# Second cross attention: making the first text piece's halves in the image part, and the value weights' rest earlier

## What was changed

GpSimd: the rest of the key weights moves from ahead of the image squares to behind the rest of the fourth image piece; the rest of the first text piece moves from behind the image squares to between the third and the fourth piece's squares; the rest of the value weights moves ahead of the rests of the second and third text piece. ScalarE: the high half of the first text piece moves from behind the image part to just behind the third image piece's root, and no longer waits for the last image keys. The wait ahead of the memset of V4 now names the text rests, which are last. No work is added or taken away.

```diff
@@ -617,25 +617,20 @@
             rest_image(1)
             pool.wait_ge(S("moe_acc"), TT)
             pool.memset(QB4, 0.0).then_inc(S("cleared"), 1)
-            pool.wait_ge(S("wk_hi"), 4)
-            rest(pool, WKS4[1], WK4, WKS4[0]).then_inc(S("wk_split"), 1)
-            for n in range(5):
-                squares_image(n)
-                if n < 3:
-                    rest_image(n + 2)
 
             def rest_text(b, c):
                 pool.wait_ge(S("cols_hi"), plus(b * 3, SPLIT0 + 5 + c + 1))
                 rest(pool, CLO[c], CC[c], CHI[c]).then_inc(S("cols_split"), 1)
 
             def cross(b, first, last):
+                if first:
+                    pool.wait_ge(S("wk_hi"), 5)
+                    rest(pool, WVS4[1], WV4, WVS4[0]).then_inc(S("wk_split"), 1)
                 rest_text(b, 1)
                 rest_text(b, 2)
                 if first:
-                    pool.wait_ge(S("wk_hi"), 5)
-                    rest(pool, WVS4[1], WV4, WVS4[0]).then_inc(S("wk_split"), 1)
                     pool.wait_ge(S("i_vout"), 16 * 9)
-                    pool.wait_ge(S("wk_split"), 5)
+                    pool.wait_ge(S("cols_split"), SPLIT0 + 8)
                     pool.memset(V4[64:65, 10, :], 0.0).then_inc(S("cleared"), 1)
                     pool.wait_ge(S("cleared"), 3)
                 else:
@@ -655,7 +650,15 @@
                 if not last:
                     rest_text(b + 1, 0)
 
-            rest_text(0, 0)
+            for n in range(5):
+                squares_image(n)
+                if n < 3:
+                    rest_image(n + 2)
+                if n == 1:
+                    pool.wait_ge(S("wk_hi"), 4)
+                    rest(pool, WKS4[1], WK4, WKS4[0]).then_inc(S("wk_split"), 1)
+                if n == 2:
+                    rest_text(0, 0)
             cross(0, True, False)
             n0 = chain.n
             per = KC * 2 * 3 - 2 * 3
@@ -914,10 +917,16 @@
             act.wait_ge(S("c_qr"), 1)
             A(RS4[:, 0:512], PS[:, 0, :], ACT.Sqrt, bias=eps6, scale=1.0 / C).then_inc(S("c_qstd"), 1)
 
+            def text_hi(b, c):
+                act.wait_ge(S(f"ld_text{c}"), plus(b * 16, 16))
+                A(CHI[c], CC[c], ACT.Copy).then_inc(S("cols_hi"), 1)
+
             for u, (kind, n, j) in enumerate(IMAGE):
                 w = IW[n]
                 if kind == "K" and n:
                     image_key(u, n, j)
+                if (kind, n, j) == ("V", 3, 0):
+                    text_hi(0, 0)
                 if kind == "K" and n == 0 and j == KC - 1:
                     image_hi(2)
                 if kind == "R":
@@ -929,10 +938,6 @@
                         image_hi(n + 3)
                 if (kind, n, j) == ("K", 4, KC - 1):
                     A(WVS4[0], WV4, ACT.Copy).then_inc(S("wk_hi"), 1)
-
-            def text_hi(b, c):
-                act.wait_ge(S(f"ld_text{c}"), plus(b * 16, 16))
-                A(CHI[c], CC[c], ACT.Copy).then_inc(S("cols_hi"), 1)
 
             def keys_out(b, u):
                 c, j = u // 4, u % 4
@@ -1013,8 +1018,6 @@
                     keys_out(b + 1, 1)
                 spread(3)
 
-            act.wait_ge(S("c_k"), KC * 5)
-            text_hi(0, 0)
             cross(0, True, False)
             with act.Fori(1, B - 1) as b:
                 cross(b, False, False)
```

## The program it belongs to

```python
ctx_img = context[:, :IMG_TOKENS]
ctx_txt = context[:, IMG_TOKENS:]
q = rms_norm(x @ w_q.T + b_q, g_q).reshape(b, -1, HEADS, HEAD_DIM)
k = rms_norm(ctx_txt @ w_k.T + b_k, g_k).reshape(b, -1, HEADS, HEAD_DIM)
v = (ctx_txt @ w_v.T + b_v).reshape(b, -1, HEADS, HEAD_DIM)
k_img = rms_norm(ctx_img @ w_k_img.T + b_k_img, g_k_img).reshape(b, -1, HEADS, HEAD_DIM)
v_img = (ctx_img @ w_v_img.T + b_v_img).reshape(b, -1, HEADS, HEAD_DIM)
img_x = attention(q, k_img, v_img)
txt_x = attention(q, k, v, kv_mask)
out = (txt_x + img_x).reshape(b, -1, DIM)
return out @ w_o.T + b_o
```

## Where the time went without the edit

| | us |
|---|---|
| time, median of 3 runs | 2889.96 (2887.16 to 2892.07) |
| the profiled execution's own time | 2887.32 |
| span of the profiled execution | 2885.5 |
| TensorE matmul busy | 2666.2 (92% of the span) |
| VectorE busy | 1244.9 (43%) |
| ScalarE busy | 1051.5 (36%) |
| GpSimd busy | 793.4 (27%) |

### Its profile

The page is one execution under the profiler, slowest core; times in us unless marked ns, Lnnn a source line. Parts: engine busy times, 40 slices in busy tenths (PEclk is TensorE's granted clock), DMA queues, the critical chain, the costliest instruction groups (busy, mean ns, idle before and its releaser), DMA issues.

```text
span 2885.5 us, 38096 instructions
## 1 busy us (share of the span) xinstructions
PE 2666.2 (92%) x13172; PEld 1951.8 (68%) x13172; DVE 1244.9 (43%) x2535; ACT 1051.5 (36%) x2189; POOL 793.4 (27%) x585
## 2 busy tenths in 40 slices
PE   8999999997689999999799999999999898889696
PEld 5888888874467777767577777777877454435374
DVE  4433333336533333344264464455446263364243
ACT  4555555542311111122253554554455222225111
POOL 2444444430000000035524314403422331152101
PEclk9999999998789999999799999999999987999798
DMA  4222222216333443342111011011011220102322
GB/s 186 89 94 87 93 89 94 94 38 226 129 118 144 175 175 151 125 181 94 64 46 37 25 45 45 15 53 38 29 38 59 110 90 1 58 1 88 146 114 99
DMA packets 62717, 258.52 MB, mean 90 GB/s; under 512 B 7168, under 2 KB 15488, under 8 KB 57104
## 3 DMA queue, kind: packets, MB, share of 16 engines
q1 hardware_dynamic: 60048, 248.65, 23.1%
q0 software_dynamic: 2560, 8.39, 0.9%
HBM read 235.50 MB, written 29.38 MB: 92 GB/s over the span
## 4 chain that ended last, share of the span: by engine, by line
PE 59%; issue 23%; POOL 8%; DVE 6%; ACT 2%; DMA 1%; POOLq 0%; SPq 0%; DVEq 0%; ACTq 0%
PE PS L1793 10%; PE PS L1732 9%; PE PS L1733 8%; PE PS L1734 8%; PE PS L1810 5%; PE PS L1749 5%; POOL ARENA L648 2%; POOL split L133 2%; PE PS L2170 2%; PE PS L2329 2%; POOL ARENA L650 2%; PE PS L1852 1%; DVE ARENA L1695 1%; PE PS L1802 1%; DVE ARENA L1598 1%
## 5 line engine op out<-in xcount | busy, mean ns | idle before, releaser
L133 POOL TENSOR_TENSOR split<-ARENA,split 128x512 fp32r<-128x512 f32 (+2 forms) x241 | 401.9, 1669 | 1322.6 <-ACT split L935 481.5
L1732 PE MATMUL PS<-split 128*128 128x512 f32 (+5 forms) x1716 | 678.5, 395 | 30.4 <-POOL split L133 23.5
L1733 PE MATMUL PS<-split 128*128 128x512 f32 (+5 forms) x1716 | 661.6, 386 | 0.0
L1734 PE MATMUL PS<-split 128*128 128x512 f32 (+5 forms) x1716 | 660.7, 385 | 0.0
L1793 PEld LDWEIGHTS PS<-ARENA 128*128 128x128 f32 x1680 | 318.2, 191 | 129.0 <-issue 97.9
L1732 PEld LDWEIGHTS PS<-split 128*128 128x128 f32 (+3 forms) x1716 | 321.6, 187 | 123.9 <-issue 35.8
L1793 PE MATMUL PS<-ARENA 128*128 x1680 | 393.4, 377 | 0.0
L1733 PEld LDWEIGHTS PS<-split 128*128 128x128 f32 (+3 forms) x1716 | 321.9, 188 | 69.8 <-issue 6.1
L1734 PEld LDWEIGHTS PS<-split 128*128 128x128 f32 (+3 forms) x1716 | 321.5, 187 | 68.1 <-issue 0.9
L747 ACT ACTIVATE XNT<-PS 128x128 f32<-128x128 f32 (+1 forms) x210 | 57.9, 276 | 516.1 <-PE PS L1793 516.1
L1810 PE MATMUL PS<-ARENA,XNT 128*128 (+1 forms) x420 | 214.9, 594 | 0.0
(11 more groups left out here) (312 smaller groups left out, 3696.7 us busy)
## 6 DMA issues: line engine op xcount, KB each, us to landing
ARENA<-in_m0w SPq DMA_DIRECT2D x88, 768.0 KB, 9.5
ARENA<-in_ctx SPq DMA_DIRECT2D x104, 512.0 KB, 3.5
ARENA<-in_m1w SPq DMA_DIRECT2D x24, 768.0 KB, 9.1
ARENA<-in_ctx SPq DMA_DIRECT2D x16, 1024.0 KB, 4.8
sorted_m<-in_zeros SPq DMA_DIRECT2D x2, 3840.0 KB, 25.1
ARENA<-in_ctx SPq DMA_DIRECT2D x8, 640.0 KB, 3.8
ARENA<-sorted_m SPq DMA_DIRECT2D x18, 256.0 KB, 4.4
result_m<-ARENA SPq DMA_DIRECT2D x18, 256.0 KB, 2.0
```

The source lines that it names most:

```text
L133: return eng.tensor_tensor(dst, src, hi.bitcast(F32), ALU.subtract)
L1732: M(out, a[0], b[0], start=start, stop=False)
L1733: M(out, a[0], b[1], start=False, stop=False)
L1734: return M(out, a[1], b[0], start=False, stop=stop)
```

## Forecast, written ahead of the run

TensorE was taken to set the pace, its long gaps all waiting for GpSimd's rests. Savings of 3.3 + 1.5 + 6.2 + 9 = 20 us gave 2870 us, range 2863 to 2877.

## Measured

Change in run time: -0.55%.

| | before | after |
|---|---|---|
| time, median of 5 runs, us | 2889.52 (2887.16 to 2892.07) | 2873.91 (2873.33 to 2876.57) |
| ratio of the times | | 0.9945, 95% interval 0.9934 to 0.9956 |
| the profiled execution's own time, us | 2887.32 | 2876.57 |
| its span, us | 2885.5 | 2874.7 |
| TensorE matmul busy, us | 2666.2 | 2665.3 |

The change saves 15.6 us by these times.

A forecast was written before the change was run, and what follows sets the result against it.

The forecast's parts named there:

- First gap: Image key norm's matmul waits for squares behind the key weights' rest: 3.3 us go, plus about 1.5 us of slower-clock matmuls.
- Second gap: First text keys, idle 9.42 us behind the first text piece's rest, then wait only for VectorE's last image-value copy: 6.2 us saved.
- Third gap: First text values wait 10.83 us for three rests; value weights' rest goes first, some 2 us of waits remain: about 9 us saved.
- The way to slower: GpSimd's 4.5 us rest in the image part delays the fourth piece's squares, TensorE waits: 2897 us; chance of slower 0.02.

The follow-up runs named there:

- the second, 2877.04: The unaltered changed kernel measured again, beside the kernel before on one chip: 2877.04 us against 2888.71 us, ratio 0.9959.

## Afterwards

### Why the prediction was right in time and wrong in its terms

The predicted 2870 us, range 2863 to 2877, held the first measured 2873.91 us and missed the second, 2877.04, by a hair. The forecast was 20 us saved; the times show 15.6 and 11.7 us, and the traces 11.4 us in the stretch of the kernel that the change touches, from the first query matmul to the sum of squares of the first text piece. That the first time fell into the range was in part luck: 2889.52 us less 11.4 is 2878.1, above it. The main cause of what was saved is one part: the value weights' rest placed ahead of the rests of the second and third text piece. Put into the kernel before by itself it shortened that stretch from 153.94 to 143.53 us, 10.4 of the 11.4 us. The main cause of what was missing is VectorE, slowed by the moved rests: with all three rests at other places, where VectorE multiplies nothing, the stretch was 132.09 us and the kernel 2866.88 us against 2889.14 us. That is 21.85 us less in the stretch, near the 20 us of the forecast.

- **First gap, 3.3 us, with 1.5 us of slow matmuls behind it.** With the key weights' rest made later, TensorE was to find the first image piece's squares ready. The mechanism was right. TensorE no longer waits for these squares, and it reached the matmul that sums the second piece's squares 51.46 us after the first query matmul instead of 56.60 us: 5.1 us gained against 4.8 predicted. Most of the gain was lost at once: up to the same matmul of the third piece, TensorE took 27.11 us instead of 23.06. The key weights' rest now runs beside VectorE's multiplications of the second piece's keys, which took 8.06 us instead of 5.81, so TensorE waited 2.08 us for the copies of values that stand behind them in VectorE's list, and the clock fell. With this rest alone put back, the stretch was 2.7 us longer than with the whole change. Where only the value weights' rest had been moved, moving this one too brought 1.15 us (143.53 to 142.38). So the net worth of the move is 1 to 3 us, depending on what else has moved.
- **Second gap, 6.2 us to be saved.** With the first text piece's halves made in the image part, the text keys were to wait for VectorE's copy of the last image values alone. This step failed. It took VectorE's copy of the last image values, at 1401.83 us, as a fixed point, and looked only at whether GpSimd would have the text piece's rest done in time. It had, but the copy came later. Counted from the first query matmul, that copy ended at 108.9 us before (1401.83 less 1292.94) and at 113.0 us after (1408.90 less 1295.94), while the wait ahead of the text keys shrank only from 9.42 to 6.38 us. Two rests did most of it: the text piece's, beside the third piece's multiplications (8.20 instead of 6.05 us, and 1.91 us of wait ahead of the last image keys), and the value weights', beside the fourth piece's (4.86 instead of 2.74 us). With the text piece's halves made behind the image part again, the stretch took 142.38 us, against 142.57 with the whole change: the step was worth nothing. With all three rests off VectorE's multiplications the copy ended 102.5 us after the first query matmul, and the wait ahead of the text keys was 3.61 us.
- **Third gap, 9 us to be saved.** The value weights' rest, made ahead of the other text pieces' rests, was to run while TensorE makes keys, and some 2 us of new waits were to stay. Right, and a little small: 10.4 us by itself. The two new limits that were named, the second text piece's rest and the first squares, are there with 0.90 and 1.00 us.
- **The way to slower** (squares of the fourth image piece late, TensorE waiting for them) did not happen: no matmul that sums image squares waits for GpSimd after the change. The harm of the rest in the image part came through VectorE, whose slowing by GpSimd the prediction left out.

How GpSimd slows VectorE is shown by the durations. A multiplication of keys, which reads keys and reciprocal roots, both in SBUF, takes 0.69 us with GpSimd idle. One that began at 1379.67 us beside a rest of 4.62 us ended 0.54 us after that rest, and so did the first beside each of the other two moved rests (0.54 and 0.55 us after their ends). When the same rests are moved away, the groups return to 5.90, 6.04 and 2.74 us. The reciprocal ahead of them took 3.35 us with a rest beside it and without one. The Trainium skill, "SBUF — State Buffer", section "Who interferes with whom", has the rule: "A DVE instruction with two SBUF inputs contends with a GpSimd instruction that reads SBUF". This case's trace agrees: 3.62 us for the multiplication that met a rest, 0.69 us without.

A wait of TensorE costs more than its own length where the clock falls behind it. After the 2.08 us wait the granted clock was 0.68 of full speed over 3.5 us, where the kernel without that wait shows 1.00, and the piece took 3.88 us longer. Here the matmuls of 512 columns start 0.43 us apart at the lower level, 1.2 GHz, and 0.23 us apart at 2.4 GHz. The Trainium skill, "TensorE: Matmul & The Clock Gate", Part 1, names the same two levels. The three waits for VectorE went from 10.4 to 3.6 us when the rests were moved off its multiplications, and the stretch got 10.5 us shorter.

### What to carry to other kernels

Before you move an operation of GpSimd into a place where GpSimd is idle, look at what VectorE does there: here a long GpSimd operation held up the VectorE multiplications with two inputs in SBUF that started beside it, and all that stands behind them in VectorE's list. Places that cost nothing in these traces were VectorE's reciprocals, its copies out of PSUM (128x512 elements took 0.69 us with a rest beside them and without, in the later text passes) and its idle time. One input alone is not enough: a `tensor_scalar` from SBUF to SBUF took 1.72 us beside a rest and 0.92 us without one (lines below). And when you price a gap by the next limit behind it, check that this limit stays where it is once the moved work runs elsewhere.

### What was not expected of the hardware

Short GpSimd operations hold VectorE up too. While GpSimd makes squares, operations of 1.0 to 1.6 us one behind the other, four multiplications took 5.4 to 6.1 us instead of 2.74, 1.3 to 1.5 us each, in the kernel before as well. The moved rests came on top of that: in the change the first multiplication of the third piece took 3.62 us and the other three, beside squares, about 1.5 us each (8.20 less 3.62, by three).

An operation with one input in SBUF was held up too. VectorE's `tensor_scalar` for the text mask, before, beside the first text piece's rest (1403.48 to 1407.97), and then in the changed kernel, with GpSimd idle:

```profile
1406.97 1.72 DVE L1489 TENSOR_SCALAR ARENA<-ARENA,SM 128x1344 f32<-128x1344 int16 x1
```

```profile
1414.15 0.92 DVE L1492 TENSOR_SCALAR ARENA<-ARENA,SM 128x1344 f32<-128x1344 int16 x1
```

Before, it ended 0.72 us after the rest. No run tested this on purpose.
